# Edge attention of a graph network: gate products over the whole array, scores beside the keys, softmax chain over three turns

### What does this kernel compute?

```python
def _conv_per_edge(x_src, edge_attr, edge_sh, Wang, Wlin, W1, b1, W2):
    rad = relu(edge_attr @ W1 + b1) @ W2
    g = edge_sh @ Wang.T
    return x_src * g @ Wlin * rad
q = (node_attr @ Wq).reshape(n, H, DQ // H)
k = _conv_per_edge(x_src, edge_attr, edge_sh, Wang_k, Wlin_k, W1k, b1k, W2k)
v = _conv_per_edge(x_src, edge_attr, edge_sh, Wang_v, Wlin_v, W1v, b1v, W2v)
alpha = einsum('ehq,qk,ehk->eh', q[dst], Wdot, k)
attn = segment_softmax(alpha, dst)
out = segment_sum(attn[..., None] * v, dst) @ Wout
```

### What was edited?

The 64-row gate weights are copied at the start into two tiles of 128 rows, each with the other group's 64 rows set to zero, and each gate matmul then takes the whole 128-row tile `sh`. The scores of turn i - 1 move on TensorE from the head of turn i to behind its keys. The chain of the softmax moves: the first scan stays in turn i but goes behind the keys, the second scan, the difference and ScalarE's exponential go to the next turn, the sum to the one after, and the weight transposes come one turn later than before. VectorE's order inside a turn changes with it.

```diff
--- before.py
+++ after.py
@@ -2267,6 +2267,8 @@
         w_hi = sb("w_hi", [4 * EA, 4 * D], FR)
         w_lo = sb("w_lo", [4 * EA, 4 * D], FR)
         stack = sb("stack", [P, 4 * D], FR)
+        gate_w = sb("gate_w", [P, 2, 2 * D], FR)
+        of_group = sb("of_group", [P, 2])
         wlin_k = sb("wlin_k", [D, DQ])
         wlin_v = sb("wlin_v", [D, D])
         b1 = [sb(f"b1_{n}", [2 * HID, 1]) for n in range(2)]
@@ -2314,6 +2316,8 @@
         w_clear = sem("w_clear")
         w_cut = sem("w_cut")
         stacked = sem("stacked")
+        group_set = sem("group_set")
+        gates_set = sem("gates_set")
         const = sem("const")
         heads = sem("heads")
         x_got = [whole_sem(f"x_got{s}") for s in range(XR)]
@@ -2457,6 +2461,7 @@
         def _(pe):
             pe.wait_ge(w_in, n_w)
             pe.wait_ge(stacked, 32)
+            pe.wait_ge(gates_set, 2)
             pe.wait_ge(const, 10)
 
             def exists(m):
@@ -2486,8 +2491,8 @@
                 pe.wait_ge(a_hid, min(i + 2, N))
                 if j >= 1:
                     pe.wait_ge(a_out, j)
-                if chain_at(i - 2) is not None:
-                    pe.wait_ge(a_wt, 3 * chain_at(i - 2) + 3)
+                if chain_at(i - 3) is not None:
+                    pe.wait_ge(a_wt, 3 * chain_at(i - 3) + 3)
                 for k in range(K):
                     mm = nc.tensor.matmul(turn_ps[:, k // GT, k % GT * P:(k % GT + 1) * P], spot[j % 2][:, k, :],
                                           weighted[j % 2][:, k, :], start=True, stop=True)
@@ -2589,17 +2594,14 @@
                 pe.wait_ge(sh_in[s], 32 * (r // 2 + 1))
                 bank = ring_bank(5 * r + n)
                 for g in range(2):
-                    rows = slice(g * 64, (g + 1) * 64)
-                    mm = nc.tensor.matmul(bank[:, g, :], stack[rows, n * D:(n + 1) * D], sh[s][rows, :],
+                    mm = nc.tensor.matmul(bank[:, g, :], gate_w[:, g, n * D:(n + 1) * D], sh[s][:],
                                           start=True, stop=True)
                 mm.then_inc(done, 1)
 
             for i in ITERATIONS:
                 j = i - LAG
-                if on(i - 1):
-                    scores(i - 1)
-                if chain_at(i - 2) is not None:
-                    turn_weights(chain_at(i - 2), i)
+                if chain_at(i - 3) is not None:
+                    turn_weights(chain_at(i - 3), i)
                 if on(j):
                     values(i, j)
                 if on(i + 1):
@@ -2610,6 +2612,8 @@
                     hidden(i + 1)
                 if on(i):
                     keys_and_radial(i)
+                if on(i - 1):
+                    scores(i - 1)
                 if on(i + 1):
                     turn_q(i + 1)
                     gates(i + 1, 0, p_gk)
@@ -2666,13 +2670,13 @@
             for i in ITERATIONS:
                 if on(i - LAG - 1):
                     keep_rows(i - LAG - 1)
-                if chain_at(i - 2) is not None:
-                    keep_weights(chain_at(i - 2))
+                if chain_at(i - 3) is not None:
+                    keep_weights(chain_at(i - 3))
                 if on(i + 1):
                     keep_x(i + 1)
                     keep_hidden(i + 1)
-                if chain_at(i) is not None:
-                    n = chain_at(i)
+                if chain_at(i - 1) is not None:
+                    n = chain_at(i - 1)
                     act.wait_ge(v_drop, n + 1)
                     if n >= 1:
                         act.wait_ge(p_wt, n)
@@ -2685,13 +2689,23 @@
             dve.wait_ge(const, 10)
             nc.vector.tensor_copy(iota[:], iota_i[:]).then_inc(const, 1)
             dve.wait_ge(const, 11)
-
-            def gate(i):
+            for g in range(2):
+                nc.vector.memset(of_group[g * 64:(g + 1) * 64, g:g + 1], 1.0).then_inc(group_set, 1)
+                nc.vector.memset(of_group[(1 - g) * 64:(2 - g) * 64, g:g + 1], 0.0).then_inc(group_set, 1)
+            dve.wait_ge(group_set, 4)
+            dve.wait_ge(stacked, 32)
+            for g in range(2):
+                nc.vector.tensor_scalar(gate_w[:, g, :], stack[:, 0:2 * D].bitcast(F32), of_group[:, g:g + 1], None,
+                                        ALU.mult).then_inc(gates_set, 1)
+
+            def gate_keys(i):
                 dve.wait_ge(p_gk, i + 1)
                 dve.wait_ge(a_xt, i + 1)
                 if i >= 2:
                     dve.wait_ge(p_lk, i - 1)
                 nc.vector.tensor_tensor(x_gk[i % 2][:], ring_ps[(5 * i) % 2][:], x_t[i % 2][:], ALU.mult).then_inc(v_gk, 1)
+
+            def gate_values(i):
                 dve.wait_ge(p_gv, i + 1)
                 if i >= VR:
                     dve.wait_ge(p_lv, i - VR + 1)
@@ -2749,7 +2763,7 @@
                     dve.wait_ge(p_score, i - 1)
                 nc.vector.tensor_tensor(prod[s][:], bank[:, 0, :], rkq[:], ALU.mult).then_inc(v_prod, 1)
 
-            def find_most(n):
+            def find_top(n):
                 s = n % 2
                 dve.wait_ge(p_score, scored_by(n))
                 dve.wait_ge(flag_in[s], 32 * (n // 2 + 1))
@@ -2757,6 +2771,9 @@
                     dve.wait_ge(v_most, n)
                 nc.vector.tensor_tensor_scan(out=top[:], data0=neg[s][:, 0:2 * P], data1=score_ps[:], initial=-BIG,
                                              op0=ALU.add, op1=ALU.max).then_inc(v_top, 1)
+
+            def find_drop(n):
+                s = n % 2
                 dve.wait_ge(v_top, n + 1)
                 if n >= 1:
                     dve.wait_ge(p_wt, n)
@@ -2778,20 +2795,24 @@
             for i in ITERATIONS:
                 j = i - LAG
                 if on(i):
-                    gate(i)
+                    gate_keys(i)
                 if on(j):
                     find_spots(j)
-                    weigh(i, j)
                 if on(i):
+                    gate_values(i)
                     spread_queries(i)
                 if on(j):
+                    weigh(i, j)
+                if chain_at(i - 1) is not None:
+                    find_drop(chain_at(i - 1))
+                if chain_at(i - 2) is not None:
+                    add_weights(chain_at(i - 2))
+                if on(j):
                     finish_values(i, j)
-                if chain_at(i) is not None:
-                    find_most(chain_at(i))
-                if chain_at(i - 1) is not None:
-                    add_weights(chain_at(i - 1))
                 if on(i):
                     keys(i)
+                if chain_at(i) is not None:
+                    find_top(chain_at(i))
 
 
 def attention_output(nc, a, whole_sem, spent, sums_table, next_table, x1_table, ident, row_first, row_next, has_edges, x_res, feats,
```

### What does the profiler show before the change?

One profiled execution on the slowest core, in us unless ns is written; L12 is line 12 of the kernel. 1 busy time (PEld: TensorE's weight loads), 2 busy tenths in 40 slices (PEclk: granted clock), 3 DMA queues, 4 the chain that ended last, 5 costly groups with the idle time before them and its releaser, 6 DMA issues. The chain is left out here.

```text
span 5128.2 us, 73227 instructions
## 1 busy us (share of the span) xinstructions
PE 4212.7 (82%) x26457; PEld 3164.2 (62%) x26457; DVE 3301.0 (64%) x4164; ACT 1969.6 (38%) x2683; POOL 2003.3 (39%) x1949
## 2 busy tenths in 40 slices
PE   3444545499999999999479999999999999999613
PEld 2444444488888888887446666666666666666512
DVE  4555556654555555543358888888888888888517
ACT  3433434455555555543123333333333333333202
POOL 2222221000000000000477777777777777777251
PEclk8666767799999999999689999999999999999855
DMA  4566667787878888753267777777777777777350
GB/s 83 59 61 62 61 60 63 156 266 241 260 243 255 247 250 256 244 149 102 60 180 209 205 202 209 203 202 204 202 204 204 202 206 204 202 206 203 100 93 25
DMA packets 1013701, 877.68 MB, mean 171 GB/s; under 512 B 705371, under 2 KB 811239, under 8 KB 1013217
## 3 DMA queue, kind: packets, MB, share of 16 engines
q1 hardware_dynamic: 951409, 742.04, 56.9%
q0 software_dynamic: 61936, 130.95, 11.2%
HBM read 594.87 MB, written 277.52 MB: 170 GB/s over the span
## 5 line engine op out<-in xcount | busy, mean ns | idle before, releaser
L2452 POOL DMA_INDIRECT e_x_rows<-x_table,src_s x1616 | 1642.8, 1017 | 555.1 <-issue 450.3
L1171 PE MATMUL acc<-t_wide,scaled 128*128 128x512 f32 (+1 forms) x6370 | 1418.2, 384 | 24.4 <-DVE t_wide L1263 24.4
L1171 PEld LDWEIGHTS acc<-t_wide,scaled 128*128 128x128 f32 x6370 | 1157.1, 188 | 268.1 <-issue 24.8
L1263 DVE CAST t_wide<-t_ring 128x1792 fp32r<-128x1792 uint8 x490 | 536.0, 1094 | 690.9 <-PE acc L1171 690.9
L1206 ACT CAST t_wide<-t_ring 128x1280 fp32r<-128x1280 uint8 (+1 forms) x490 | 646.7, 1320 | 645.1 <-PE acc L1171 645.1
L566 PE MATMUL lists_rows_ps<-lists_hot_lo,lists_hot_hi 128*128 128x196 fp8e4 x3200 | 443.9, 317 | 452.2 <-DVE lists_hot_hi L491 452.2
L566 PEld LDWEIGHTS lists_rows_ps<-lists_hot_lo,lists_hot_hi 128*128 128x128 fp8e4 x3200 | 384.6, 124 | 508.2 <-DVE lists_hot_hi L491 471.8
L1637 POOL MEMSET l_wdot<- 64x64 f32 x1 | 0.1, 146 | 1462.1 <-POOLq L1369 1462.1
L359 ACT CAST lists_staged<-lists_rows_ps 128x784 uint8<-128x784 f32 x400 | 314.1, 815 | 530.7 <-PE lists_rows_ps L566 530.4
L2631 ACT COPY e_out_rows<-e_turn_ps 128x1024 f32<-128x1024 f32 x202 | 204.4, 1012 | 681.9 <-PE e_turn_ps L2492 681.9
L2492 PE MATMUL e_turn_ps<-e_weighted,e_spot 128*128 128x128 f32 x3232 | 414.5, 282 | 10.9 <-DVE e_weighted L2723 10.8
(11 more groups left out here) (262 smaller groups left out, 5074.5 us busy)
## 6 DMA issues: line engine op xcount, KB each, us to landing
sums_table<-e_out_rows SPq DMA_DIRECT2D x202, 576.0 KB
t_ring<-adjacency_bytes SPq DMA_DIRECT2D x245, 400.0 KB, 3.5
t_ring<-adjacency_bytes SPq DMA_DIRECT2D x245, 384.0 KB, 4.0
q_first<-hop_zeros_q SPq DMA_DIRECT2D x101, 512.0 KB, 4.8
e_sh<-parts_sh SPq DMA_DIRECT2D x404, 128.0 KB
e_ea<-parts_ea SPq DMA_DIRECT2D x404, 128.0 KB
e_q_rows<-q_first SPq DMA_DIRECT2D x404, 128.0 KB
e_same<-same_row SPq DMA_DIRECT2D x404, 128.0 KB
```

Of the source, the lines that this page charges most:

```text
L1171: mm = nc.tensor.matmul(acc[c][:, 0:n], U[p][:, b, :], wide[m % WIDE_RING][:, lo:lo + n], start=(b == 0 and p == 0), stop=(b == NB - 1 and ...
L1263: nc.vector.tensor_copy(wide[m % WIDE_RING][:, 0:SHARE], ring[m % RING][:, 0:SHARE]).then_inc(wide_dve, 1)
L2452: nc.gpsimd.indirect_dma_start(x_rows[i % XR][:, g * GT + t, :], None, x1_table, bass.IndirectOffsetOnAxis(ap=src_ix[:, at:at + 1], axis=0 ...
```

### How fast was the old version?

| | before |
|---|---|
| median of 3 runs | 5135.59 us (5132.06 to 5135.89) |
| profiled execution: its time, its span | 5130.28 us, 5128.2 us |
| 3200 to 3700 us: TensorE, VectorE, ScalarE, GpSimd busy | 491.8, 408.2, 174.8, 368.5 us |
| the same stretch: granted TensorE clock | 1.00 |
| 2700 to 4700 us: all waits of TensorE that the trace names | 13.2 us in 45 (for ScalarE's `e_out_rows` copy) |
| 2700 to 4700 us: largest waits of VectorE, all for TensorE | 179.4 us (`e_x_gv`), 79.3 us (`e_lw`), 43.0 us (`e_x_gk`) |
| 2700 to 4700 us: GpSimd's 1464 gathers | 1492.7 us busy, 405.5 us between issues, 101.7 us for TensorE's x transposes |
| a turn at 3703 us: hidden pair (full array, 512 columns each), from its start to the start of the next product | 3708.14 to 3708.78 us |
| 2700 to 4700 us: busy by the gate matmuls | 180.7 us, 726 matmuls, mean 494 ns of one |

### Faster or slower?

The edit saved 1.0% of the run time.

| | before | after |
|---|---|---|
| median of 6 runs each, one chip | 5133.9 us | 5081.9 us (5078.8 to 5089.0) |
| ratio after to before, 95% interval | | 0.9898 [0.9886, 0.9911] |
| span of the profiled execution | 5128.2 us | 5076.0 us |
| x copies of the attention, first to last start | 2574.5 to 4774.8 us | 2577.1 to 4720.0 us |

The change makes the kernel 52 us faster. The attention itself, from the first to the last copy of x, went from 2200.3 to 2142.9 us, 57.4 us less; it starts 2.6 us later, and 356.0 us instead of 353.4 us follow its last x copy.

A forecast was written before the change was run, and what follows sets the result against it. TensorE's own sequence was taken as the bound: -0.27 us a turn net from shape changes and gates, +0.145 us from the fourth turn's wait, so -0.125 us times 202 turns, -25 us. Predicted 5105 us, range 5070 to 5128.

The forecast's parts named there:

- That only TensorE's sequence counts: Edge attention, 202 turns: TensorE is busy 492 of 500 us, so VectorE's new order alone moves nothing.
- The price of a change of shape: TensorE's products: spreading hands over in 1.99 us, values in 1.89, so about 0.10 us per change of array shape.
- How many went: TensorE's turn loses changes after query transposes, after the spreading product and at scores beside keys: 0.30 us a turn.
- The price of full-array gates: Gate matmuls on TensorE: a full-array pair takes 0.445 us against 0.43, adding 0.03 us a turn for both gates.
- The fourth turn gives back: Every fourth turn, weight transposes' wait for ScalarE's copy grows from 0.30 to about 0.88 us: 0.145 us a turn.
- The sum: Edge attention: -0.27 + 0.145 = -0.125 us a turn, times 202 turns = -25 us.
- The way to the other side: Gates on TensorE: padded pair costs 0.64 us, a turn changes by +0.27 us, 5190 us; slower given 0.07.
- The limit by GpSimd: Attention turns: GpSimd's gathers, about 10.7 us a turn against 11.0 now, stop any gain beyond some 65 us.

### Why was the prediction right in direction and range, and too small in size?

5105 us were predicted, 5070 to 5128, which is 31 us less than the 5135.6 us known then; 5081.9 us came, 52 us less than the kernel before.

**The main cause.** TensorE ran almost without a gap (492 of 500 us busy) through a fixed sequence of products in each of 202 turns, and the changes of array shape between two products that the change took away had cost it about 0.18 us each. A shape is the rows x columns of the array that a product uses; before, full-array products, 64-row gates and 64-column scores took turns. The change takes the number of changes of shape from ten to five in a turn, pays 0.41 us for the larger gate matmuls, and an ordinary turn fell from 10.78 to 10.29 us. A swap of two neighbours in the changed kernel, which adds two changes of shape and no matmul, lengthened the turn from 10.30 to 10.66 us and took the ratio to the kernel before from 0.9898 to 1.0033. The five changes of shape that stay in every turn were not priced.

**That only TensorE's sequence counts: right.** With VectorE's new order and the later exponential and sum, but the old gates and the scores at their old place, an ordinary turn took 10.77 us, one with the transposes of the weights (every fourth) 11.73 us, and the ratio to the kernel before was 1.001 [1.000, 1.002]. With the 64-row gates put back into the full change, it was 1.001 as well.

**The price of a change of shape: too low.** The prediction took 0.10 us from two products, the spreading one with a change of shape behind it (1.99 us) and the value product with none (1.89 us). But these two differ without any change of shape as well: in the changed kernel, with full-array work on both sides, the spreading product takes 1.71 us and the value product 1.79 us. That 0.08 us hid part of the price, and 0.10 + 0.08 is 0.18 us, which the swap shows too.

**How many went: miscounted.** The prediction counted three, those it could see as a longer handover of another product. It left out the one from the key gate to the spreading product and one of the two around the old place of the scores, because it took the 0.43 us of a 64-row gate pair for pure work. Five went: transposes to key gate, key gate to spreading, spreading to value gate, value gate to scores, scores to values.

**The price of full-array gates: too low as well.** It was put at 0.03 us a turn (0.445 against 0.43 us a pair). The 0.445 us came from a long row of products of one shape, while the 0.43 us of the 64-row pair held part of a change of shape. With the scores behind it both times, the value-gate pair took 0.64 us with the full-array gates alone put into the kernel before, and 0.43 us in that kernel itself: 0.21 us more a pair, 0.42 us a turn. The turns of the change give the same, 5 x 0.18 - 0.49 = 0.41 us. As the 0.41 us are fitted to the last row below, only the first two rows test the two prices. Measured is one ordinary turn against 10.78 us, and in brackets the mean of some 140 such turns from 2700 to 4700 us:

| variant | changes of shape gone | worked out, us a turn | measured (mean) |
|---|---|---|---|
| full-array gates alone | 3 | -0.54 + 0.41 = -0.13 | -0.12 (-0.12) |
| scores moved, 64-row gates | 1 | -0.18 | -0.16 (-0.14) |
| both (the change) | 5 | -0.90 + 0.41 = -0.49 | -0.49 (-0.47) |

The two edits together take one change of shape more than their sum, since only then does the value gate meet the value product in the same shape. That is why -25 us from the gates alone and about nothing from the rest made -52 us together: the two errors of the prediction, 0.60 us too little saved and 0.38 us too little paid, partly cancelled. That the time fell inside the range is in part luck.

**The fourth turn gives back: right, with a step left out.** In every fourth turn the weight transposes wait for ScalarE to copy the same PSUM tile. With the scores moved away, this wait was to grow from 0.30 to 0.88 us and grew to 0.84; that turn became 11.98 instead of 11.72 us, where +0.31 us was forecast. The step left out: the copy starts when the spreading product ends, and the transposes start 1.26 us behind the start of the copy in both kernels (3735.45 to 3736.71 us before, 3718.44 to 3719.70 us after). The value gate now starts earlier against the copy, 0.28 instead of 0.11 us ahead of it, so what the change of shape in front of it had cost comes back as wait in that turn. Filling the wait with the scores of the turn ahead made the kernel 20 us faster still (5056.1 against 5076.0 us on one chip).

**The sum.** With the single turns, (3 x -0.49 + 0.26)/4 = -0.30 us a turn, times 202 is -61 us; with the means of all turns from 2700 to 4700 us (10.776 to 10.302 us, weight turns 11.717 to 11.985 us) it is -0.289 us, -58 us. The attention became 57.4 us shorter, and the parts ahead of and behind it took 5.2 us more. The prediction had -0.125 us a turn.

**The way to the other side** (a padded gate pair at 0.64 us, 5190 us) had the better price for the gates: it put them at +0.42 us a turn, and 0.41 to 0.42 us was measured. What failed in it was the saving, which it took as 0.30 us where 0.90 us came.

**The limit by GpSimd.** Its gathers, at about 10.7 us a turn, were to stop any gain beyond some 65 us. The change did not come that far. With the wait filled the kernel was 72 us below the one before, a little beyond it: GpSimd no longer waited for TensorE and issued eight gathers in 10.69 us, as forecast, but TensorE still did not wait for it. Its pace is no fixed figure either, as one gather took 967 ns in the mean in the changed kernel and 1022 ns with the wait filled. Where the limit lies stays open.

The Trainium skill, TensorEngine Tiling (Array Packing), section Tiling Modes, states that a change of tiling mode makes TensorE drain. The traces agree: behind a gate pair of another shape the first weight load of the spreading product begins with its matmul, behind one of the same shape 0.23 us earlier, and the cost is 0.18 us a change here.

### What carries over to other kernels?

Where TensorE runs without gaps, list its products in order with their shapes (rows x columns of the array) and count the changes. In this loop one shape was worth more than packing two 64-row matmuls side by side: a pair between full-array products saved 0.21 us and brought two changes of 0.18 us. Price a product from its start to the start of the next, and compare only the same product with other neighbours, or swap two neighbours to read the price alone. Small work taken from in front of a wait makes the wait grow; leave it there in just those turns that wait.

### What did the hardware show that was not expected?

- Half-empty matmuls over the whole array cost about 0.2 us more a pair, near the 0.223 us that one matmul of this form took in the hops, and were still the better choice, as each 64-row pair brought two changes of shape at 0.18 us.
- The two 64-row matmuls of a pair do run side by side: before, 726 of them took 180.7 us of busy time, 0.249 us each, while one lasts 494 ns in the records; the padded ones took 285.0/808 = 0.353 us each at 435 ns. So the records of the kernel before already showed that the 64-row pair shares its time, which the forecast of 0.03 us for padding passed over.
- The three chips ran the kernel before in 5133.9, 5180.1 and 5128.1 us, a spread of 1% that is as large as the effect. The turns were the same (10.78 us on the first; 10.77 us on the slow one, in the kernel with only VectorE's order and the later chain). In that kernel the hops, which come earlier, began at 1040.8 instead of 994.8 us, so the 46 us lie in the stage ahead of them.
